# Heads' weighted sum in a four-layer graph network: one float32 stationary block of 128 features becomes two blocks of 64, one per half of the array's columns

**Profiler page.** The page is one execution under the profiler, slowest core; times in us unless marked ns, Lnnn a source line. Parts: engine busy times, 40 slices in busy tenths (PEclk is TensorE's granted clock), DMA queues, the critical chain, the costliest instruction groups (busy, mean ns, idle before and its releaser), DMA issues. The chain is left out here.

```text
span 1819.9 us, 41965 instructions
## 1 busy us (share of the span) xinstructions
PE 1691.4 (93%) x10300; PEld 1433.4 (79%) x10300; DVE 1541.7 (85%) x3847; ACT 1269.0 (70%) x2305; POOL 1027.9 (56%) x1769
## 2 busy tenths in 40 slices
PE   6998699999999999999999999999998996779993
PEld 5665588888888888888888888888885775658883
DVE  3245699999999999999999999999985888946766
ACT  3222788888888787888888888888765674367762
POOL 1102577777777777777777777777754552321100
PEclk9999799999999999999999999999996998867776
DMA  7000000000000000000000000000000000000002
GB/s 136 1 1 0 4 14 9 13 9 13 9 13 9 13 9 13 11 10 12 9 12 9 13 9 13 9 13 9 13 8 1 1 1 1 1 0 1 1 1 47
DMA packets 56102, 21.39 MB, mean 12 GB/s; under 512 B 46320, under 2 KB 55536, under 8 KB 56048
## 3 DMA queue, kind: packets, MB, share of 16 engines
q1 hardware_dynamic: 54064, 20.07, 5.0%
q10 hardware_dynamic: 1984, 0.66, 0.2%
HBM read 18.62 MB, written 2.10 MB: 11 GB/s over the span
## 5 line engine op out<-in xcount | busy, mean ns | idle before, releaser
L388 POOL TENSOR_SCALAR ng<-mx 128x1 f32<-128x1 f32 x640 | 317.8, 497 | 482.1 <-DVE mx L1120 462.5
L636 ACT ACTIVATE ex<-sc,ng 128x512 f32<-128x512 f32 x576 | 419.2, 728 | 238.5 <-POOL ng L388 238.5
L1143 DVE SCALAR_TENSOR_TENSOR pr<-sc,cc,ex 128x512 f32<-128x512 f32 x576 | 525.5, 912 | 1.6 <-ACT ex L636 1.1
L1120 DVE CUSTOM_DVE_ANT_0 sc<-bank,A 128x512 f32<-128x512 f32 x576 | 393.4, 683 | 52.0 <-PE bank L814 36.6
L702 PE MATMUL bank<-ident,pr 128*128 128x128 f32 x2560 | 405.1, 283 | 0.7 <-DVE v_lo_all L1152 0.6
L702 PEld LDWEIGHTS bank<-ident,pr 128*128 128x128 f32 x2560 | 322.9, 145 | 103.2 <-issue 28.2
L871 PE MATMUL bank<-pT 128*128 128x256 f32 x1024 | 306.4, 381 | 1.1 <-DVE v_lo_all L1152 1.0
L606 ACT COPY pT<-bank 128x512 f32<-128x512 f32 x384 | 227.0, 591 | 67.4 <-PE bank L702 60.3
L873 PE MATMUL bank<-v_hi_all,x_st_all 128*128 128x256 f32 x512 | 240.3, 469 | 0.0
L808 PE MATMUL bank<-XT,hr 128*128 (+1 forms) x512 | 223.8, 437 | 11.6 <-issue 8.4
L809 PE MATMUL bank<-XT,hl 128*128 (+1 forms) x512 | 202.8, 396 | 0.0
(11 more groups left out here) (154 smaller groups left out, 3270.1 us busy)
## 6 DMA issues: line engine op xcount, KB each, us to landing
bb_pair<-in_L_gnn_bh_dram SPq DMA_DIRECT2D x64, 128.0 KB, 2.9
wo_slot<-in_L_gnn_W_out_dram SPq DMA_DIRECT2D x128, 32.0 KB, 1.9
G<-in_x_dram SPq DMA_DIRECT2D x4, 512.0 KB, 9.0
X<-in_x_dram SPq DMA_DIRECT2D x4, 512.0 KB, 6.9
out_dram<-X SPq DMA_DIRECT2D x16, 128.0 KB, 2.2
A<-in_adj_dram SPq DMA_DIRECT2D x4, 256.0 KB, 4.7
v_st_all<-in_L_gnn_Wh_dram ACTq DMA_DIRECT2D x4, 128.0 KB, 6.1
ex<-in_L_gnn_W_dram ACTq DMA_DIRECT2D x4, 32.0 KB, 7.5
```

Of the source, the lines that this page charges most:

```text
L388: pool.tensor_scalar(ng[:, slot], mx[:, slot], -1.0, None, ALU.mult).then_inc(ph.neg, 1)
L636: act.activation(ex[:, k % 4, :], sc[:, k % 4, :], ACT.Exp, bias=ng[:, k % 4:k % 4 + 1]).then_inc(ph.E, 1)
L1120: dve.tensor_tensor_reduce(sc[:, k % 4, :], src, A[:, t, :], 1.0, LOWEST, ALU.mult, ALU.max, mx[:, k % 4:k % 4 + 1]).then_inc(ph.mx, 1)
L1143: dve.scalar_tensor_tensor(out=pr[:, kp % 4, :], in0=sc[:, kp % 4, :], scalar=cc[:, kp % 4:kp % 4 + 1], in1=ex[:, kp % 4, :], op0=ALU.not_ ...
```

**Starting point.**

| | before |
|---|---|
| time, median of 2 runs | 1822.7 us (1819.12 to 1826.28) |
| profiled execution | span 1819.9 us; the two timed runs took 1826.28 and 1819.12 us |
| whole span: PE, PEld busy | 1691.4, 1433.4 us |
| whole span: DVE, ACT, POOL busy | 1541.7, 1269.0, 1027.9 us |
| 150 to 1380 us (heads): PE, PEld busy | 1189.41, 1037.60 us of 1230 |
| 150 to 1380 us: DVE, ACT, POOL busy | 1166.08, 962.86, 899.03 us |
| 150 to 1380 us: granted TensorE clock | 0.98 |
| 1380 to 1500 us (outer): PE busy, clock | 119.94 us of 120, 0.93 |
| L871, the float32 product | 1024 instructions, 381 ns mean |

**Task.**

```python
def gat_layer(x, graph, W, b):
    h = x @ W
    s = jnp.einsum('bnd,bmd->bnm', h, h) * graph
    s = jnp.where(s == 0.0, NEG_INF, s)
    a = jax.nn.softmax(s, axis=2)
    return jnp.einsum('bnm,bmd->bnd', a, h) + b      # the weighted sum
heads = jax.vmap(lambda W, b: gat_layer(flow_x, graph, W, b))(Wh, bh)
cat = jnp.moveaxis(heads, 0, 2).reshape(B, N, H * D)
x = jax.nn.leaky_relu(cat, negative_slope=0.01)
out = gat_layer(x, graph, W_out, b_out)
return jax.nn.leaky_relu(out, negative_slope=0.01)
# x: (16, 512, 64), graph: (512, 512), Wh: (8, 64, 128), W_out: (1024, 64)
```

**Modification.** The float32 product of each part is made as two products, one for features 0 to 63, written to partitions 0 to 63 of the bank, and one for features 64 to 127, written to partitions 64 to 127. Both have all 128 nodes of the part as rows and the same 256 moving columns. Nothing else differs.

```diff
@@ -868,8 +868,9 @@
                                 hs = 2 * p if (u, part) == (1, 0) else 2 * (1 - p) + slot
                                 high, low = hb_hi[:, hs, part, :], hb_lo[:, hs, part, :]
 
-                                pe.matmul(left, hb_heads[:, hs, part, :], pT_left[:, slot, part, :],
-                                          start=(part == 0), stop=False)
+                                for c in range(2):
+                                    pe.matmul(left[c * D:(c + 1) * D, :], hb_heads[:, hs, part, c * D:(c + 1) * D],
+                                              pT_left[:, slot, part, :], start=(part == 0), stop=False)
                                 pe.matmul(right, high, pT_hi[:, slot, part, :], start=False, stop=False)
                                 pe.matmul(right, high, pT_lo[:, slot, part, :], start=False, stop=False)
                                 mm = pe.matmul(right, low, pT_hi[:, slot, part, :], start=False,
```

**Outcome.** Run time went up by 7.1%.

The changed kernel took 1947.8 us against 1822.7 us, 125 us more; the ratio is 1.071 with a 95% interval from 1.062 to 1.080. Times are medians of all runs of a kernel, while ratios are taken over its undisturbed runs alone, as some executions run slower at a lower granted clock, so a ratio is not exactly the quotient of two medians.

What follows compares the result with a forecast made beforehand. TensorE, busy 1189 of 1230 us in the heads' attention, was taken as the bound; (0.215 us for the second block + 0.37 us for switching width) x 512 products = 300 us, so 2120 us, between 2005 and 2240 us.

Steps and rivals of the forecast that it cites:

- the kernel would be clearly slower: Whole kernel: slower by over 2%, chance 0.92; within 2% 0.06, faster by over 2% 0.02.
- a charge for the second block: Heads' attention, each of 512 float32 products: second block's first instruction overlaps the first block's second, so 0.215 us is added.
- the changes of width: Heads' attention, around each of 512 float32 products: entering and leaving half width costs 0.18 + 0.19 = 0.37 us.
- comes out almost whole: Heads' attention, 150 to 1380 us: TensorE is busy 1189 of 1230 us, so its added work lengthens the kernel almost fully.
- the case of full overlap with the changes of width paid: Heads' attention: both blocks fully side by side, switches still costing 0.37 us per product; 189 us added, 2012 us.

**Why the prediction was right in direction and too high in size.**

The forecast was 2120 us with a range from 2005 to 2240 us; the kernel took 1947.8 us, outside that range on the low side. That the kernel would be clearly slower, and that the array's change to half width would be a large part of it, was right. Of the 300 us that it added up, 110 us were a charge for the second block that did not exist, 13 us were too much for the changes of width, and 51 us of real TensorE time did not come out, because the kernel before had left about as much of TensorE's time unused.

**The main cause.** The kernel is slower because the change sends the array to half width and back. Each float32 product of two 64-feature blocks stands alone between products that use all 128 columns, so TensorE goes to half width and back 512 times, at 0.344 us each time: 0.093 us more before the first half-width instruction, 0.048 us between its two passes (a float32 product runs as two instructions one after the other) and 0.20 us before the full-width stream runs again, read as distances of starts in the two traces. That is 176 us of TensorE time. That it is the change of width is shown by two runs and the trace of the first: with one of the two blocks left out of three parts in four the kernel still took 1944.9 us; with the same instructions gathered so that two parts share one stretch of half width it took 1864.9 us, and the period of a unit fell by 0.35 us for each stretch saved; and in the trace of the one-block run two instructions alone at half width hold the stream for the same 0.58 us as four. The period of a unit was 9.953 us with one block and 9.973 us with two, against 8.984 us at full width. The Trainium skill says in "TensorEngine Tiling (Array Packing)", Key Properties, that a change of the tiling mode drains TensorE. This case's trace agrees: the weight load behind the half-width block stood still for 0.39 us each time, 197.0 us in all.

**The price of a change of width was forecast well in its total.** It was taken from the outer attention, where a product of 64 rows between full ones costs 0.37 us more than its columns do, 0.18 us going in and 0.19 us coming out. The change of columns cost 0.344 us, but split otherwise, 0.09 us going in, 0.05 us between the passes and 0.20 us coming out. So the carrying over from rows to columns was partly lucky: the total agrees, and no run shows that it must.

**The step that failed: the second block was charged 0.215 us.** The prediction let the second block's first instruction run beside the first block's second one and gave each block's remaining pass a slot of its own, 110 us in all. No row of the kernel before showed two such blocks, so this was a guess. The traces show the first passes of the two blocks 7 ns apart and the second passes, 267 ns later, 6 ns apart; both blocks are done in the time of one. With both blocks sent to the same half of the columns the kernel took 2107.6 us, 160 us more than the changed kernel: 0.42 us for each of the 384 products touched. So the overlap is complete and hides 0.43 us a product, and that term of the sum should have been 0. The Trainium skill's page "TensorE: Matmul & The Clock Gate", section "Why this matters for your kernels", says that small products in distinct row groups of the array run at the same time, with starts at most 4 ns apart, and calls distinct column groups symmetric. Here it was the two column halves, and the starts lay 6 to 7 ns apart.

**The second miss: "comes out almost whole".** The prediction took it that TensorE's added work would lengthen the kernel by nearly all of itself. TensorE was given 176 us, and 125 us came out. With TensorE busy 989.8 of 1000 us before, it looked as if nothing could be hidden. But a busy share close to 1 does not show small gaps: matmuls overlap by 0.1 us and more (an fp32r product of 256 columns is 0.28 us long and the next one starts after 0.12 us; a transpose is 0.27 us long and the product behind it can start after 0.03 us), so a start that comes 0.1 to 0.2 us late leaves the engine "busy". The distances of starts show 0.38 us a unit of such gaps before, 49 us over 128 units, which vanish when TensorE is slower and the others have their results ready in time. The prediction also named the case of full overlap with the changes of width paid, 189 us of added time. That was the right mechanism for the two blocks, and 51 of the 64 us by which it still missed the measured 125 us are these gaps.

**What filled those gaps before.** It was not VectorE's own work: with its subtraction cut from 512 to 128 columns the kernel before stayed at 1812.6 us (ratio 0.999, interval 0.995 to 1.003), although VectorE was busy 987 of 1000 us. Half of what the cut freed, 44.3 of 88.6 us, went into a longer multiplication on VectorE, which waits for GpSimd's operations. In part it was the chain through ScalarE to the hidden features' rounded copy: with ScalarE's copy ahead of it cut from 568 to 246 ns the kernel before became 1.1% faster (interval 0.984 to 0.994), and the distance from the last transpose to the product behind it that needs this copy fell from 156 to 28 ns. The distance from the last fp32r product to the scores hardly moved, 201 to 184 ns. Where a unit's first scores are late, they start 0.24 to 0.43 us after GpSimd ends the low half of the same features, and with the same figures in the kernel before and in the two with a shortened operation. That makes GpSimd's operation the likely holder; no run shortened it, so it is not shown, and what in turn holds GpSimd stays open.

**What to carry to other kernels.**

Two float32 blocks in the two halves of the array's columns ran fully side by side here, so splitting a 128-column block gained nothing and cost nothing in itself; what cost time was every change between half-width and full-width products, 0.34 us at the upper clock level. If half-width products are needed, put as many of them together as the buffers allow, since the price was per stretch, with two, four or eight instructions in it. And measure the slack of a busy TensorE by the distances between starts, not by its busy share.

**What was not expected of the hardware.**

- A float32 product is two passes per block, and with two blocks the passes pair up across the blocks (7 ns, 260 ns, 6 ns between the four starts). Weight loads overlapped as well: those of the second pass began about 50 ns after the first pass's matmuls, although all four use the same 128 rows.
- A weight load of 64 columns took 134 ns against 190 ns for 128 columns, so halving the columns does not halve the load.
- VectorE's multiplication L1143 has no fixed time: 933 ns on average before, 816 ns in the slower kernel and 1030 ns where another VectorE operation was shortened, each for the same 128 x 512 elements. It and GpSimd's operations keep each other waiting. L1143 takes 0.74 us with no long GpSimd operation under way and otherwise ends 0.55 us after that operation. GpSimd's small L388 (128 x 1) takes 0.22 us alone; started while L1143 runs, it ends 75 to 81 ns after L1143 and takes up to 0.67 us (334 of 445 times in the kernel before, from 300 to 1300 us).
